# A linear-attention and expert kernel on one core: one normalisation step changes its engine, a bias product gets narrower, and the order of PE's transposes changes

## The chip, the cores and the metric

The kernel runs on one core of a Trainium2 chip. The metric is the device time of one execution in microseconds (us), the median of the runs. The engines are PE (TensorE), DVE (VectorE), ACT (ScalarE), POOL (GpSimd) and SP (SyncE, which issues transfers). Each runs its own list of instructions in order and waits for the others through semaphores.

## What is computed

One block of a network over 4096 tokens of 256 features: gated linear attention with 16 heads, then a mixture of 8 experts of which each token uses two. Everything is float32.

```python
h = _layernorm(x) * (1 + ca) + sa
x = x + ga * attention(h)
h = _layernorm(x) * (1 + cb) + sb
x = x + gb * experts(h)

# attention
q, k, v = h @ Wq, h @ Wk, h @ Wv              # 16 heads of 16
gk = log_sigmoid(h @ Wgk1 @ Wgk2 + bgk2) / 16
state = state * exp(gk_t) + outer(v_t, k_t)   # token after token
out_t = state @ q_t
out = (_layernorm(out) * gamma + beta) * silu(h @ Wg)
return out @ Wout

# experts
scores = h @ Wr + br                          # top 2 of 8, softmax over the two
y_e = gelu(h @ W1[e] + b1[e]) @ W2[e] + b2[e]
```

## The kernel before

The attention part goes over 32 blocks of 128 tokens, the expert part over up to 72 tiles of 128 rows. The list of every engine is written by hand: `walk` calls the engine's `step(s, u, front, back, finish, route)` for s = -1 to 33. One call is named a turn below. A turn works on four blocks at once: `front` makes the projections, gates and decays of block f = s + 1; `back` makes scores, outputs and the new state of block s; `finish` normalises the output of block s - 1, projects it (y), adds the residual (x1) and normalises that; `route` picks the experts of block s - 2 and sends its rows to DRAM. `nextx` (part of front) normalises x of block s + 2. u and v = 1 - u choose between double buffers. The turns 4 to 29 stand in a hardware loop of 13 rounds with two turns each (L421); the others are written out.

The names used later:

- `st_x`, `mv_x`: statistics of the next x (DVE L815, L816); ACT makes 1/sqrt in column 2 (L696, L697, semaphore x_scale); then POOL writes `xn` = (x - mean) * scale (L592, in `norm_x_end`, semaphore xn_ready). PE transposes xn into `p_tr` (L1240); ACT scales that into `hT` and its rounded copy `hT_hi`; DVE makes the rest `hT_lo` (L881).
- `p_gz`: PE projects hT on the gate weights (L1190) and adds the gate's bias with a product of `ones_r` and `zb_r` (L1191). zb_r has 128 partitions, of which two hold the bias in two parts and the others zeros.
- scores(0), scores(1): PE products of 32-row slices of qkT and `qbd` into `p_s` (L1140); DVE masks each half into `am` (mask(0) and mask(1), L875, tile w_hi in the profile). `qbd` is made by POOL (L611) from qkT, which ACT copies (L756).
- outputs: PE products into `p_o`; ACT copies them to `oT`; PE transposes oT back (L1251, semaphore ot_ready); DVE multiplies by e_pos into `o_tok` (L976) and takes its statistics (L982, L994).
- x1: DVE adds y and the residual (L919), takes statistics (L925, L934); ACT makes the scale; DVE normalises into `rows` (`standardise`, L821, semaphore xn2_ready); PE transposes rows into `p_v` (L1256, semaphore x2T_ready); ACT scales that into `h2T` for the router in the next turn.
- route: top two (L909, L922), `hot` (L929), gap_e (ACT L761), weights (L939 to L949), ranks (PE products of before_b and ones_b with hot into p_cum, L1247), slots (L971), pos (L991), and POOL's two indirect transfers (L647).
- state: DVE adds into state_sum (L967), POOL scales twice (L637, L639).

The products of PE that share a line number (L1105, L1124) come from two helpers, `mm` and `transposes`, and are told apart by tile.

Of the kernel before, what the change touches and what calls it, by code (L numbers as in the profile page):

```python
# [22 lines left out]
F32 = mybir.dt.float32  # L23
F32R = mybir.dt.float32r
# [3 lines left out]
ALU = mybir.AluOpType  # L28
# [3 lines left out]
P = 128  # L32
# [6 lines left out]
def build(nc, x, Wq, Wk, Wv, Wg, Wgk1, Wgk2, bgk2, gamma, beta, Wout, W1, b1, W2, b2, Wr, br, cond, wmod, out):  # L39
    _, T, D = x.shape  # L40
# [21 lines left out]
    with ExitStack() as ctx:  # L62
        places = {}

        def sb(name, shape, dt=F32):
            places[name] = (nc.sbuf_base + ALIGN - 1) // ALIGN * ALIGN
            return ctx.enter_context(nc.sbuf_tensor(name, shape, dt, align_bytes=ALIGN))
# [34 lines left out]
                        for i in range(2))  # L102
        wout = sb("wout", [P, KD, D])
        wgk1 = sb("wgk1", [P, KD, RANK])

        zb_r = sb("zb_r", [P, D], F32R)
        wr = sb("wr", [P, KD, E])
        gam = sb("gam", [P, D])
        bet = sb("bet", [P, D])
# [437 lines left out]
        def _(pool):  # L547
# [32 lines left out]
            order.then(nc.gpsimd.tensor_copy(pad_rows[:, ID:ID + 1], ids[:, NC:NC + 1]))  # L580
            nc.gpsimd.memset(one_e[:], 1.0)
            nc.gpsimd.memset(eps[:], EPS)
            order.then(nc.gpsimd.memset(state[:], 0.0))
            for r in rows:
                nc.gpsimd.memset(r[:], 0.0)
            nc.gpsimd.tensor_copy(zb_r[:], state[:])
            nc.gpsimd.memset(vbd[:], 0.0).then_inc(consts_made, 1)
            pool.wait_ge(consts_made, 1)

            def norm_x_end(n, u):  # L590
                wait_apart(pool, *([] if isinstance(n, int) and n < 2 else [(xT_ready, n - 1)]), (x_scale, n + 1))
                nc.gpsimd.tensor_scalar(xn[u][:], x_in[u][:], mv_x[:, 0:1], mv_x[:, 2:3],  # L592
                                        ALU.subtract, ALU.mult).then_inc(xn_ready, 1)

            norm_x_end(0, 0)

            for n, (w, w_r, hi_r) in enumerate(((wqk, wqk_r, wqk_hi_r), (wv, wv_r, wv_hi_r))):
                pool.wait_ge(w_hi_made, n + 1)
# [2 lines left out]

            def step(s, u, front, back, finish, route):
                f, v = s + 1, 1 - u
                nextx = front and not (isinstance(s, int) and s + 2 >= NC)
                if nextx:
                    norm_x_end(s + 2, u)
                if front:

                    pool.wait_ge(qkT_taken, f + 1)
# [190 lines left out]
        def _(dve):  # L800
# [22 lines left out]
            def norm_x(n, u):  # L823
                ln.begin(n)
                if isinstance(n, int):
                    dve.wait_ge(xin_loaded[u], 16 * (n // 2 + 1))
                else:
                    dve.wait_ge(xin_loaded[u], (n - u) * 8 + 16)
                after(dve, xn_ready, n)
                statistics(ln, x_in[u][:], st_x, mv_x, x_stats)  # L830

            norm_x(0, 0)
            dve.wait_ge(mod_ready, 1)
            V.tensor_copy(b1_col[:], p_tr[:, 0:E * KF])
            setup.then(V.tensor_copy(mods[:], p_tr[:, E * KF:E * KF + 8]))
# [11 lines left out]

            dve.wait_ge(gate_w_loaded, 16 * 4)
            setup.then(V.tensor_copy(zb_hi, zb))
            setup.then(V.tensor_copy(zb_r[0:2, :], zb))  # L850
            setup.then(V.tensor_scalar(zb_hi, zb_r[0:2, :].bitcast(F32), ident[0:2, 1:2], None, ALU.mult))
            V.tensor_tensor(zb_r[0:2, :], zb, zb_hi, ALU.subtract).then_inc(gate_split, 1)
            for n, (w, at) in enumerate(((wgz[:, :, 0:D], slice(0, D)),
                                         (p_a[0].rearrange("p (j n) -> p j n", j=KD), slice(D, 2 * D)))):
                dve.wait_ge(gate_hi_made, n + 1)
# [6 lines left out]
            def step(s, u, front, back, finish, route):  # L862
# [69 lines left out]
                if finish:  # L932
                    yo.sync(apart=True)
                    V.bn_aggr(mv_1[:, 0:2], st_1[:]).then_inc(x1_stats, 1)  # L934
                if route:

                    dve.wait_ge(gap_exp, r + 1)
                    dve.wait_ge(hot_ready, r + 1)
                    ro.mark(V.tensor_scalar(wt[:, 0:1], gap_e[:], 1.0, None, ALU.add))  # L939
                    V.scalar_tensor_tensor(out=wt_a[:], in0=hot[:, 1, :], scalar=gap_e[:, 0:1], in1=hot[:, 0, :],  # L940
                                           op0=ALU.mult, op1=ALU.add)
                    ro.sync()
                    ro.mark(V.reciprocal(wt[:, 1:2], wt[:, 0:1]))
# [159 lines left out]
        def _(pe):  # L1103
# [23 lines left out]
            def step(s, u, front, back, finish, route):  # L1127
# [59 lines left out]
                if front:  # L1187
                    pe.wait_ge(hT_hi_ready, f + 1)
                    after(pe, silu_ready, f)
                    project(p_gz[:], wgz_hi_r, wgz_r, False)  # L1190
                    mm(p_gz[:, D:2 * D], ones_r[:], zb_r[:], False, True).then_inc(gz_ready, 1)  # L1191
                if back:
                    scores(1)
                if front:
# [42 lines left out]
                if nextx:  # L1237
                    pe.wait_ge(xn_ready, s + 3)
                    after(pe, score_taken, s - 1)
                    transposes(p_tr, xn[u], KD, xT_ready)  # L1240
                if route:
                    pe.wait_ge(hot_ready, s - 1)
                    if front:
                        pe.wait_ge(e_ready, f + 1)
                    for n, counts in enumerate((before_b, ones_b)):
                        for k in range(TOP):
                            last = mm(p_cum[:, n * E:(n + 1) * E], counts[:], hot[:, k, :], k == 0, k == TOP - 1)  # L1247
                    last.then_inc(rank_ready, 1)
                if back:
                    pe.wait_ge(oT_taken, s + 1)  # L1250
                    transposes(p_o[:, D:2 * D], oT, KD, ot_ready)  # L1251
                if finish:
                    pe.wait_ge(xn2_ready, s)
                    if front:
                        pe.wait_ge(vn_ready, f + 1)
                    transposes(p_v[:, D:2 * D], rows[v], KD, x2T_ready)  # L1256

            walk(pe, step)

# [70 lines left out]
```

## Time and profile before

| | us |
|---|---|
| median of 3 runs (932.05 to 932.66) | 932.64 |
| the profiled execution | 932.05 |
| its span from first to last instruction | 930.3 |
| PE busy | 864.3 |
| DVE busy | 587.1 |
| ACT busy | 469.5 |
| POOL busy | 448.5 |

The attention part lasts until about 440 us of the span, then tables are made and rows wait for transfers until about 457 us, and the expert part fills the rest. In the attention part the turns follow each other every 12 us or so. The profile shows for each instruction its start, its length, and, where its engine stood idle before it, for how long and for which instruction of another engine it waited. The lengths of neighbours overlap, as each engine starts an instruction before the last one has drained; the distance between two starts is what an instruction costs its engine. The chain of waits follows the end of the program back from instruction to instruction.

### The profile page before, as it was taken

Reading aid. Unit: us, or ns where it says so; the run is one execution under the profiler, and the core shown is the slowest. Engines: PE = TensorE matmul, PEld = TensorE weight load, DVE = VectorE, ACT = ScalarE, POOL = GpSimd, SP = SyncE. Lnnn points to the kernel's source line nnn. Section 1 sums busy time; section 2 is a strip of 40 time slices with the busy share of each in tenths; the row PEclk is TensorE's granted clock in tenths of the full one; section 3 lists DMA queues with packets and bytes.
Section 4 is the critical chain, followed back from the end, with each engine's and each line's share of the span. In section 5 each row is a group of like instructions: output and inputs, shape, how many; then the busy total and the mean of one; then the engine's idle time right before and its main releaser. Section 6 shows DMA issues by size and latency. Waiting matters only on the chain.

```text
span 930.3 us, 24611 instructions
## 1 busy us (share of the span) xinstructions
PE 864.3 (93%) x6743; PEld 753.4 (81%) x6744; DVE 587.1 (63%) x1446; ACT 469.5 (50%) x1425; POOL 448.5 (48%) x452
## 2 busy tenths in 40 slices
PE   5699999999999999996299999999999999999994
PEld 4477777877777777774299999999999999999994
DVE  2568777777777777774544646565474555654743
ACT  1466666666666666662054444444435344444341
POOL 3357766766676676662024343433343343334342
PEclk9999999999999999995599999999999999999997
DMA  6921111111111111111562222222222222222221
GB/s 230 381 83 59 53 52 58 58 58 58 52 52 52 57 52 52 58 48 42 175 212 44 40 41 41 41 41 41 41 39 43 35 45 36 41 40 44 38 39 24
DMA packets 51449, 62.64 MB, mean 67 GB/s; under 512 B 6274, under 2 KB 46932, under 8 KB 51284
## 3 DMA queue, kind: packets, MB, share of 16 engines
q1 hardware_dynamic: 38548, 44.36, 14.9%
q0 software_dynamic: 12864, 17.83, 11.1%
q8 instruction: 17, 0.28, 0.1%
q14 instruction: 20, 0.16, 0.1%
HBM read 38.91 MB, written 23.27 MB: 67 GB/s over the span
## 4 chain that ended last, share of the span: by engine, by line
PE 77%; DVE 9%; issue 6%; DVEq 2%; ACT 2%; DMA 1%; SPq 1%; POOL 0%; ACTq 0%; POOLq 0%
PE p_s L1105 26%; PE p_qk L1105 11%; PE p_gz L1105 10%; PE p_v L1105 9%; PE p_cum L1105 8%; PE p_o L1105 6%; PE p_tr L1105 2%; DVE w_hi L875 2%; PE p_tr L1285 1%; PE p_o L1124 1%; PE p_qk L1124 1%; DVE rows L821 1%; DMA w_all<-in_L_wmod_dram 1%; DVE host_s_r L1089 1%; PE p_v L1124 1%
## 5 line engine op out<-in xcount | busy, mean ns | idle before, releaser
L667 POOL DMA_INDIRECT out_dram<-x,tok x68 | 166.9, 2454 | 312.1 <-DVE x L1082 296.4
L686 ACT ACTIVATE h2T<-p_tr,mods 128x128 f32<-128x128 f32 x136 | 54.9, 454 | 259.3 <-PE p_tr L1285 259.3
L1105 PE MATMUL p_s<-w_all_r,host_s_r 128*128 x544 | 143.4, 406 | 2.9 <-DVE host_s_r L1089 2.9
L1105 PEld LDWEIGHTS p_s<-w_all_r,host_s_r 128*128 128x128 f32 x544 | 98.2, 191 | 21.0 <-issue 3.3
L647 POOL DMA_INDIRECT expert_rows<-rows,pos x64 | 65.6, 1025 | 49.3 <-issue 32.4
L875 DVE TENSOR_TENSOR w_hi<-p_s,upto 128x1024 f32<-128x1024 f32 x64 | 78.1, 1220 | 12.2 <-PE p_s L1105 12.2
L1078 DVE TENSOR_TENSOR ga<-p_s,b_all 128x256 f32<-128x256 f32 x68 | 28.8, 424 | 82.8 <-PE p_s L1105 82.6
L1105 PE MATMUL p_s<-w_all,qkT_both 32*128 32x256 f32 x512 | 73.8, 404 | 7.5 <-DVE w_hi L875 5.1
L1105 PE MATMUL p_qk<-h2T,host_x 128*128 128x128 f32 x544 | 68.3, 280 | 2.5 <-ACT h2T L686 1.0
L1105 PE MATMUL p_v<-h2T,host_x 128*128 128x128 f32 x544 | 67.0, 276 | 3.8 <-DVE qkT_both L1041 2.8
L592 POOL TENSOR_SCALAR host_n<-host_x,mv_x 128x256 f32<-128x256 f32 x32 | 39.1, 1223 | 63.8 <-ACT mv_x L697 63.8
L1105 PEld LDWEIGHTS p_qk<-h2T,host_x 128*128 128x128 f32 x544 | 65.4, 196 | 3.3 <-issue 3.2
L1105 PEld LDWEIGHTS p_v<-h2T,host_x 128*128 128x128 f32 x544 | 63.6, 192 | 5.2 <-issue 4.5
L1105 PEld LDWEIGHTS p_s<-w_all,qkT_both 32*128 32x128 f32 x512 | 46.7, 186 | 24.7 <-DVE w_hi L875 13.8
L1105 PE MATMUL p_cum<-h2T,qkT_both 128*128 128x128 f32 x544 | 66.3, 275 | 0.0
L1105 PE MATMUL p_gz<-h2T,qkT_both 128*128 128x128 f32 x544 | 66.3, 275 | 0.0
L1105 PEld LDWEIGHTS p_cum<-h2T,qkT_both 128*128 128x128 f32 x544 | 63.6, 192 | 0.0
L1105 PEld LDWEIGHTS p_gz<-h2T,qkT_both 128*128 128x128 f32 x544 | 63.5, 192 | 0.0
L1075 DVE CAST tok<-ln_host 128x1 uint32<-128x1 f32 x68 | 10.4, 153 | 78.6 <-issue 78.6
L1105 PE MATMUL p_gz<-w_r 128*128 128x512 f32 x128 | 45.4, 437 | 5.5 <-DVE w_hi_r L856 5.5
L1105 PE MATMUL p_qk<-w_r 128*128 128x512 f32 x128 | 43.3, 419 | 0.0
L1091 DVE TENSOR_TENSOR host_n_r<-host_n,host_s_r 128x1024 fp32r<-128x1024 f32 x34 | 41.7, 1225 | 1.2
(209 smaller groups left out, 1958.0 us busy)
## 6 DMA issues: line engine op xcount, KB each, us to landing
ln_host<-expert_rows SPq DMA_DIRECT2D x68, 136.0 KB, 2.1
host_x<-in_L_attn_x_dram SPq DMA_DIRECT2D x64, 128.0 KB, 2.1
w<-in_L_ffn_W_dram SPq DMA_DIRECT2D x8, 1024.0 KB, 11.8
w_all<-in_L_ffn_W_dram SPq DMA_DIRECT2D x8, 1024.0 KB, 12.3
out_dram<-x SPq DMA_DIRECT2D x32, 128.0 KB, 1.7
w_all<-in_L_wmod_dram SPq DMA_DIRECT2D x1, 1536.0 KB, 6.5
expert_rows<-pad_rows SPq DMA_DIRECT2D x8, 136.0 KB, 1.7
out_dram<-x,tok POOLq DMA_INDIRECT x68, 4.7
```

What stands on the lines that cost most here:

```text
L592: nc.gpsimd.tensor_scalar(xn[u][:], x_in[u][:], mv_x[:, 0:1], mv_x[:, 2:3], ALU.subtract, ALU.mult).then_inc(xn_ready, 1)
L647: nc.gpsimd.indirect_dma_start(out=scratch, out_offset=bass.IndirectOffsetOnAxis(ap=pos[u][:, j:j + 1], axis=0), in_=rows[u][:], in_offset ...
L667: nc.gpsimd.indirect_dma_start(out=out, out_offset=bass.IndirectOffsetOnAxis(ap=tok[u][:, 0:1], axis=0), in_=y_out[u][:], in_offset=None, ...
L686: last = A.activation(dst[:, j, :], src[:, j * P:(j + 1) * P], ACT.Identity, scale=mods[:, which + 2 + j:which + 3 + j], bias=mods[:, whic ...
L821: return V.tensor_scalar(dst, src, mv[:, 0:1], mv[:, 2:3], ALU.subtract, ALU.mult)
L875: V.tensor_tensor(am[:, 2 * j:2 * j + 2, :].rearrange("p g (h t) -> p (g h) t", t=P), p_s[:].rearrange("p (h t) -> p h t", t=P), upto[:].u ...
L1075: V.tensor_copy(tok[u][:], xs[slot][:, ID:ID + 1]).then_inc(m_tok, 1)
L1078: V.tensor_tensor(y_lo[:], p_a[u][:, D:2 * D], b2_all[:, bass.ds(e * D, D)], ALU.add).then_inc(m_y_lo, 1)
L1089: V.tensor_copy(act_hi_r, act[1 - u]).then_inc(m_hi, 1)
L1091: V.tensor_tensor(act_r[1 - u], act[1 - u], act_hi_r.bitcast(F32), ALU.subtract).then_inc(m_lo, 1)
L1105: return nc.tensor.matmul(dst, lhsT, rhs, start=start, stop=stop, skip_group_check=True)
L1124: last = nc.tensor.transpose(dst[:, k * P:(k + 1) * P], src[:, k * P:(k + 1) * P], ident[:])
```

## The change

Three edits, all in the attention part.

1. `norm_x_end` moves from POOL to DVE. On POOL it stood first in each turn (and once ahead of the loop over turns); on DVE it stands behind L934 and ahead of the wait for gap_e. It is written with `standardise`, the helper that also makes L821. DVE's wait for xn_ready ahead of the statistics of x goes.
2. `zb_r` gets 2 partitions instead of 128, and the bias product takes 2 rows of `ones_r`. POOL's zeroing copy into it at the start goes, with the wait for its source.
3. On PE the transposes of the normalised x1 (`finish`) move from the end of the turn to directly behind the transposes of xn, ahead of the ranks and of the transposes of oT. They keep their waits.

```diff
-        zb_r = sb("zb_r", [P, D], F32R)
+        zb_r = sb("zb_r", [2, D], F32R)
...
-            order.then(nc.gpsimd.memset(state[:], 0.0))
+            nc.gpsimd.memset(state[:], 0.0)
             for r in rows:
                 nc.gpsimd.memset(r[:], 0.0)
-            nc.gpsimd.tensor_copy(zb_r[:], state[:])
...
-            def norm_x_end(n, u):
-                wait_apart(pool, *([] if isinstance(n, int) and n < 2 else [(xT_ready, n - 1)]), (x_scale, n + 1))
-                nc.gpsimd.tensor_scalar(xn[u][:], x_in[u][:], mv_x[:, 0:1], mv_x[:, 2:3],
-                                        ALU.subtract, ALU.mult).then_inc(xn_ready, 1)
-
-            norm_x_end(0, 0)
...
-                nextx = front and not (isinstance(s, int) and s + 2 >= NC)
-                if nextx:
-                    norm_x_end(s + 2, u)
...
-                after(dve, xn_ready, n)
                 statistics(ln, x_in[u][:], st_x, mv_x, x_stats)
 
+            def norm_x_end(n, u):
+                after(dve, xT_ready, n - 1)
+                standardise(xn[u][:], x_in[u][:], mv_x, n, x_scale).then_inc(xn_ready, 1)
+
             norm_x(0, 0)
+            norm_x_end(0, 0)
...
                     V.bn_aggr(mv_1[:, 0:2], st_1[:]).then_inc(x1_stats, 1)
+                if nextx:
+                    norm_x_end(s + 2, u)
                 if route:
...
-                    mm(p_gz[:, D:2 * D], ones_r[:], zb_r[:], False, True).then_inc(gz_ready, 1)
+                    mm(p_gz[:, D:2 * D], ones_r[0:2, :], zb_r[:], False, True).then_inc(gz_ready, 1)
...
                     transposes(p_tr, xn[u], KD, xT_ready)
+                if finish:
+                    pe.wait_ge(xn2_ready, s)
+                    if front:
+                        pe.wait_ge(vn_ready, f + 1)
+                    transposes(p_v[:, D:2 * D], rows[v], KD, x2T_ready)
                 if route:
...
-                if finish:
-                    pe.wait_ge(xn2_ready, s)
-                    if front:
-                        pe.wait_ge(vn_ready, f + 1)
-                    transposes(p_v[:, D:2 * D], rows[v], KD, x2T_ready)
```

The end of a turn on PE inside the loop, before. host_n is xn, host_o is oT, rows is the normalised x1, hot gives the ranks, and the next turn begins with p_s:

```order
L1105 MATMUL p_s<-w,w_all 128x128 x2
L1238 REGISTER_ALU
L1124 MATMUL p_tr<-ident,host_n 128x128 x2
L1105 MATMUL p_cum<-hot,before_b 128x8 x2
L1105 MATMUL p_cum<-hot,ones_b 128x8 x2
L1124 MATMUL p_o<-ident,host_o 128x128 x2
L1124 MATMUL p_v<-ident,rows 128x128 x2
L1105 MATMUL p_s<-w_all,qkT_both 128x256 x4
```

The same place of the changed kernel:

```order
L1099 MATMUL p_s<-w,w_all 128x128 x2
L1232 REGISTER_ALU
L1118 MATMUL p_tr<-ident,host_n 128x128 x2
L1118 MATMUL p_v<-ident,rows 128x128 x2
L1099 MATMUL p_cum<-hot,before_b 128x8 x2
L1099 MATMUL p_cum<-hot,ones_b 128x8 x2
L1118 MATMUL p_o<-ident,host_o 128x128 x2
L1099 MATMUL p_s<-w_all,qkT_both 128x256 x4
```

What moved: the transposes into p_v, from the last place of the turn to the one behind p_tr; ranks and oT are one place later.

The middle of a turn on DVE, before. top_i and hot belong to the router, x and st to x1, gap_e comes from ACT:

```order
L925 BN_STATS st<-x 128x6
L398 ISA
L929 TENSOR_TENSOR hot<-iota_e,top_i 128x16
L934 BN_AGGR mv<-st 128x2
L939 TENSOR_SCALAR wt<-gap_e 128x1
L940 SCALAR_TENSOR_TENSOR wt_a<-hot,gap_e 128x8
L398 REGISTER_ALU
L943 RECIPROCAL wt<-wt 128x1
```

The same place of the changed kernel:

```order
L917 BN_STATS st<-x 128x6
L397 ISA
L921 TENSOR_TENSOR hot<-iota_e,top_i 128x16
L926 BN_AGGR mv<-st 128x2
L809 TENSOR_SCALAR host_n<-host_x,mv_x 128x256
L933 TENSOR_SCALAR wt<-gap_e 128x1
L934 SCALAR_TENSOR_TENSOR wt_a<-hot,gap_e 128x8
L397 REGISTER_ALU
L937 RECIPROCAL wt<-wt 128x1
```

What moved: one operation on host_n (xn) has come in between the statistics of x1 and the user of gap_e. The line numbers are smaller by eight, as the edits above took lines out.

The beginning of a turn on POOL, before. host_n is xn, w_all is qbd, ln_host holds the scales of the output's normalisation:

```order
L592 TENSOR_SCALAR host_n<-host_x,mv_x 128x256
L609 REGISTER_ALU
L411 REGISTER_ALU
L611 TENSOR_TENSOR w_all<-qkT_both,own_pair 128x512
L619 TENSOR_TENSOR ln_host<-w,gam 128x256
L620 TENSOR_TENSOR ln_host<-w,bet 128x256
```

The same place of the changed kernel:

```order
L410 ISA
L599 TENSOR_TENSOR w_all<-qkT_both,own_pair 128x512
L607 TENSOR_TENSOR ln_host<-w,gam 128x256
L608 TENSOR_TENSOR ln_host<-w,bet 128x256
L611 COPY w<-w 128x8x2x16
```

What moved: the operation on host_n is gone and qbd is first.

## Rows read from the trace of the kernel before

**Rows 1.** Of the page, part 1: busy time, share, instructions.

```profile
PE 864.3 (93%) x6743; PEld 753.4 (81%) x6744; DVE 587.1 (63%) x1446; ACT 469.5 (50%) x1425; POOL 448.5 (48%) x452
```

**Rows 2.** Timeline of DVE, turn from 277 us: start, length, line, names, count, idle.

```profile
277.38 0.42 DVE L919 TENSOR_TENSOR x<-p_o,host_x 128x256 f32<-128x256 f32 x1 [1.15 <-PE p_o L1105]
...
278.38 0.18 DVE L934 BATCH_NORM_AGGREGATE mv<-st 128x2 f32<-128x6 f32 x1
279.34 0.15 DVE L939 TENSOR_SCALAR wt<-gap_e 128x1 f32<-128x1 f32 x1 [0.78 <-ACT gap_e L761]
...
280.50 0.49 DVE L821 TENSOR_SCALAR rows<-x,mv 128x256 f32<-128x256 f32 x1
...
281.32 0.41 DVE L976 TENSOR_TENSOR o_tok<-p_o,host_n 128x256 f32<-128x256 f32 x1
...
282.88 0.71 DVE L881 TENSOR_TENSOR w_r<-hT,w_r 128x256 fp32r<-128x256 f32 x1 [0.32 <-issue]
283.51 1.21 DVE L875 TENSOR_TENSOR w_hi<-p_s,upto 128x1024 f32<-128x1024 f32 x1
```

**Rows 3.** Timeline of PE, same turn.

```profile
280.49 0.38 PE L1124 MATMUL p_tr<-ident,host_n 128*128 128x128 f32 x2
280.70 0.20 PE L1105 MATMUL p_cum<-hot,before_b 128*128 128x8 bf16 x2
...
280.81 0.42 PE L1124 MATMUL p_o<-ident,host_o 128*128 128x128 f32 x2
281.06 0.42 PE L1124 MATMUL p_v<-ident,rows 128*128 128x128 f32 x2
281.62 1.13 PE L1105 MATMUL p_s<-w_all,qkT_both 32*128 32x256 f32 x8
...
284.21 0.28 PE L1105 MATMUL p_gz<-zb_r,ones_r 128*128 128x256 f32 x1
284.78 1.13 PE L1105 MATMUL p_s<-w_all,qkT_both 32*128 32x256 f32 x8 [0.29 <-DVE w_hi L875]
```

**Rows 4.** Timeline of POOL, two turns.

```profile
270.63 0.90 POOL L637 TENSOR_TENSOR w_all<-host_s,w 128x256 f32<-128x256 f32 x1
...
278.47 1.04 POOL L611 TENSOR_TENSOR w_all<-qkT_both,own_pair 128x512 f32<-128x512 f32 x1 [0.41 <-ACT qkT_both L756]
...
282.58 0.73 POOL L637 TENSOR_TENSOR w_all<-host_s,w 128x256 f32<-128x256 f32 x1
283.39 0.80 POOL L639 TENSOR_TENSOR host_s<-w_all,w 128x256 f32<-128x256 f32 x1
```

**Rows 5.** Timeline of DVE, the turn before.

```profile
265.44 0.42 DVE L919 TENSOR_TENSOR x<-p_o,host_x 128x256 f32<-128x256 f32 x1 [1.15 <-PE p_o L1105]
...
270.54 0.39 DVE L881 TENSOR_TENSOR w_r<-hT,w_r 128x256 fp32r<-128x256 f32 x1
270.85 1.22 DVE L875 TENSOR_TENSOR w_hi<-p_s,upto 128x1024 f32<-128x1024 f32 x1
```

**Rows 6.** Timeline of PE, the turn before.

```profile
272.29 0.92 PE L1105 MATMUL p_s<-w_all,qkT_both 32*128 32x256 f32 x6
```

**Rows 7.** Groups of instructions, 60 to 450 us: shapes, count, busy, mean ns, idle.

```profile
L881 DVE TENSOR_TENSOR w_r<-hT,w_r 128x256 fp32r<-128x256 f32 x29 | 15.8, 544 | 4.0 <-issue 3.9
```

**Rows 8.** Timeline of DVE, where POOL rests.

```profile
426.02 0.41 DVE L821 TENSOR_SCALAR rows<-x,mv 128x256 f32<-128x256 f32 x1
...
452.22 0.69 DVE L1041 COPY host_x<-w 128x1024 f32 x1 [2.44 <-issue]
```

**Rows 9.** Timeline of ACT at the start.

```profile
35.82 0.57 ACT L756 COPY qkT_both<-p_qk 128x512 f32<-128x512 f32 x1
```

**Rows 10.** Chain of waits at the start: start, length, what.

```profile
36.12 1.22 POOL host_n L592
37.34 1.02 POOL w_all L611
...
38.40 1.56 PE p_s L1105 x8
```

More of the change, by code:

```diff
@@ L849, in _ @@
             setup.then(V.tensor_copy(zb_hi, zb))
-            setup.then(V.tensor_copy(zb_r[0:2, :], zb))
-            setup.then(V.tensor_scalar(zb_hi, zb_r[0:2, :].bitcast(F32), ident[0:2, 1:2], None, ALU.mult))
-            V.tensor_tensor(zb_r[0:2, :], zb, zb_hi, ALU.subtract).then_inc(gate_split, 1)
+            setup.then(V.tensor_copy(zb_r[:], zb))
+            setup.then(V.tensor_scalar(zb_hi, zb_r[:].bitcast(F32), ident[0:2, 1:2], None, ALU.mult))
+            V.tensor_tensor(zb_r[:], zb, zb_hi, ALU.subtract).then_inc(gate_split, 1)
             for n, (w, at) in enumerate(((wgz[:, :, 0:D], slice(0, D)),
```

## The prediction, made before the changed kernel was run

> **What bounds the kernel now.** The page comes first: PE is busy for 93% of the span, DVE for 63%, POOL for 48% [rows 1]. A PE at 93% suggests that only PE's work counts. The chain of waits says otherwise for the attention part: in each turn it leaves PE after the output projection, runs through DVE for some 7 us, and comes back to PE at the second set of scores. So the timelines of one turn have to be read side by side.
>
> One loop body holds two turns, and they differ. In the turn from 277 us DVE makes x1 (L919) at 277.38, works down to L934 at 278.38, and then stands idle for 0.78 us until ScalarE has made gap_e (L939 at 279.34). It goes on to the normalisation of x1 (L821, 280.50 to 280.99), o_tok (L976, 281.32), hT_lo (L881, 282.88) and mask(0) (L875, 283.51 to 284.72) [rows 2]. PE starts scores(1) at 284.78, 0.06 us after that mask, having stood idle for 0.29 us [rows 3]. So DVE's list sets this turn. In the turn before, mask(0) starts at 270.85 and ends at 272.07 [rows 5], and PE starts scores(1) at 272.29 [rows 6], straight behind its own work: there PE sets the pace, but with mask(0) only some 0.15 us early. A delay of DVE counts nearly whole in both turns.
>
> **What sits in the shadow.** POOL's work meets DVE's at one place. L881 takes 0.39 us where it starts at 270.54, just before POOL's L637 (270.63), and that L637 then takes 0.90 us [rows 4, 5]. It takes 0.71 us where it starts at 282.88 in the middle of L637, which began at 282.58 and takes 0.73; L881 then ends at 283.59, 0.28 us behind L637's end at 283.31 [rows 2, 4]. So of the two the later one waits. The mean of 544 ns over 29 lies between the two kinds [rows 7]. The rest of PE's order in front of the next turn is short: transposes of xn to p_tr 280.49, ranks 280.70, transposes of oT 280.81, transposes of the normalised x1 (below: x2T) 281.06, scores(0) of the next turn 281.62 [rows 3].
>
> **The change, part by part.**
>
> *The normalisation of the next x goes from POOL to DVE.* POOL loses an operation of 1.22 us per turn [rows 10]; its successor L611 starts at 278.47 because ScalarE made qkT so late (the idle time in its row names L756), so in the steady loop nothing of POOL's comes sooner [rows 4]. DVE gains one 128x256 TENSOR_SCALAR, the form of L821: 0.41 us without POOL beside it, 0.49 with [rows 2, 8]. It stands between L934 and L939, in the idle 0.78 us. L934 ends at 278.56; with 0.1 to 0.3 us for two waits (the 0.32 us ahead of L881 is the nearest row [rows 2]) it ends by 279.1 to 279.35, and L939 starts at 279.34 anyway. I take nothing, for 30 turns; the upper bound is some 0.2 us a turn, 6 us. The cover is ScalarE's way from L934 to gap_e: without it 0.41 us a turn would be paid. The removed wait on xn_ready ahead of L815 was long satisfied: nothing.
>
> *The same at the start.* In the first turn POOL's L592 runs from 36.12 to 37.34, then L611 until 38.36, then PE starts scores(0) at 38.40 [rows 10]. But qkT was there at 35.82 + 0.57 = 36.39 [rows 9]. Without L592 the L611 starts about 36.45 and scores(0) at 37.5: a gain of 0.9 us, once. Scores(0) takes 1.56 us there and 1.13 later [rows 3, 10], so PE runs slower in this stretch; if the shorter idle time spares it that, up to 1.5 us more comes back. I take 0.9. The dropped POOL copy into zb_r precedes a wait for a load and is worth nothing.
>
> *The bias product has 2 rows instead of 128.* The row of it (0.28 us long, one per turn) [rows 3] is set by its 256 columns, which stay. The nearest rows with few partitions are the 32-row scores: 8 pieces of 256 columns in 1.13 us, 0.14 us each, overlapped in part [rows 3]. So it costs between nothing and -0.14 us a turn; where mask(0) is what PE waits for, it gives nothing at all. I take 0. What would speak for a gain is a rule of the Trainium skill (TensorE: Matmul & The Clock Gate, "What a matmul computes" and Part 3): the row count of the stationary operand does not set its loading time, but matmuls on different 32-row groups can run side by side. By it some 0.1 us per turn would be saved at the next scores(1), 3 us in all, if PE set the pace there.
>
> *PE's order: x2T moves ahead of the ranks and oT.* This is the large term. x2T needs L821, which ends at 280.99; PE is done with p_tr at 280.70 and used to fill the time with the ranks (0.11 us) and oT (0.25 us from start to start). x2T starts at about 281.06, as now, so nothing is gained for ScalarE, whose next use of it comes behind hT and hT_hi anyway. But ranks start at 281.31 and oT at 281.42, ending at 281.84 instead of 281.23. PE itself reaches scores(0) later by 0.11 + 0.25 = 0.36 us. DVE's o_tok, now at 281.32, waits for oT and starts at about 281.87: +0.55 us, and all of DVE's list behind it.
>
> Now the two turns. **The turn before (272 us kind):** L881 comes at 270.54 + 0.55 = 271.09. L637, no longer held, runs from 270.63 to 271.36 and L881 falls behind it: it ends at 271.36 + 0.28 = 271.64 instead of 270.93. mask(0) moves by the same 0.71 us to 271.56 and ends at 272.78; scores(1) starts at 272.84 instead of 272.29: **+0.55 us**. **The turn from 277 us:** L881 comes at 283.43, 0.04 us behind the start of L639 (283.39, 0.73 us if it is not held). It ends at 283.39 + 0.73 + 0.28 = 284.40 instead of 283.59, and since mask(0) sets scores(1) there: **+0.81 us**. If L881 wins that race instead it ends at 283.82, and the turn costs +0.23 us. I take 0.81, because PE's start of x2T from standstill can only be later than from a running queue.
>
> The hardware loop runs 13 times, so 13 turns are of the second kind; the other 17 of the 30 turns that have both front and finish are of the first. Sum: 17 x 0.55 + 13 x 0.81 = 9.4 + 10.5 = 19.9 us. The last turn with oT work has x2T early and pays only the order, 0.25 us. Less 0.9 us at the start: +19.2 us. The expert part has none of the changed code. The profiled execution took 932.05 us (span 930.3); 932.05 + 19.2 = 951.3, and the median of the runs is 0.6 us above it at most: **951.5 us**.
>
> **The rivals.**
>
> *L881 wins the port in the loop-end turn.* 13 x (0.81 - 0.23) = 7.5 us less: 944. For it: the margin is 0.04 us. Chance 0.14.
>
> *PE's own delay is all that shows.* If DVE's list catches up, the price is 0.36 us x 30 - 0.9 and perhaps the slow stretch at the start: 940 to 942. Against it: mask(0) is the last wait in every second turn. Chance 0.12.
>
> *DVE pays more.* The new instruction overruns the idle 0.78 us by 0.2 (+6), or L881 falls behind L639 in the first kind of turn too (it would have to come 0.35 us later than computed; +0.8 x 17 at most). 957 to 965. Chance 0.10.
>
> *The new DVE instruction waits for POOL.* L611 runs from 278.47 to 279.51 over the very gap [rows 4]. If the new instruction had to wait for its end as L881 does for L637's, it would end at 279.51 + 0.28 = 279.79 and L939 would start 0.45 us late, 30 times: +13.5, 965. The Trainium skill (SBUF — State Buffer, "SBUF: two separate sides") states such a lock between DVE and GpSimd for DVE operations with two SBUF inputs or in a 2-port mode. For the first kind the trace agrees (L881, above). Against the second: L821 has one SBUF tensor, runs while POOL is busy and takes 0.49 instead of 0.41 us; and its 0.41 us for 256 elements is no doubled rate, as a copy of 1024 takes 0.69 [rows 2, 8]. Chance 0.05.
>
> *Faster.* xn2 is ready when PE gets there, so x2T stands nobody up, and the narrow bias product saves its 0.14 us in each of 31 turns: -4.3 - 0.9, 927; the slow stretch spared makes it 925.5. It decides if L821 ends before p_tr's transposes do, that is if the 0.3 us between 280.70 and 280.99 vanish. Both ends hang on the same y: counted from L919's start at 277.38 PE needs 3.3 us to the end of p_tr and DVE 3.6 to the end of L821, so I see nothing that closes it. Chance 0.08. *No change*: the early part cancels a small delay, 932. Chance 0.06.
>
> **How the numbers follow.** Forecast 0.45, then 0.14, 0.12, 0.10, 0.05 on the slower side: slower 0.86, same 0.06, faster 0.08 (0.2%, 1.9 us, is what a measurement can tell from no change). The range goes from PE's delay alone to the new instruction's overrun: 940 to 958. It leaves out faster and same (0.14) and the far end.
>
> **What would show it.** After the change PE's x2T should carry an idle time of about 0.3 us put down to DVE L821's line; oT's transposes should come last; o_tok should start with an idle time on PE; L881 should take about 0.55 us in one turn and 0.97 in the other; scores(1) should wait for mask(0) in both; two turns together should last 25.8 us instead of 24.4 (11.94 from x1 to x1 [rows 2, 5] and 12.49 from scores(1) to scores(1) [rows 3, 6]). The idle time ahead of gap_e's user should shrink without L939 moving against L934. If x2T has no idle time, or o_tok starts as early behind L821 as now, the forecast is wrong at its largest term; if L881 stays at 0.4 us in the loop-end turn, the first rival holds.

## The result and the profile after

| | us |
|---|---|
| median after (956.02 to 960.76) | 957.57 |
| median before, run beside it (932.05 to 933.23) | 932.65 |
| ratio, with its 95% interval | 1.0271 [1.0245, 1.0299] |
| the profiled execution after, its span | 960.28, 958.1 |

The change costs 24.9 us, where 18.9 us were forecast (951.5 against 932.6). The time lies within the range of 940 to 958, 0.4 us under its upper end; the profiled execution lies above it.

Of the page after, part 1 (engines: busy time, share, instructions) and the first line of part 4 (the chain of waits by engine):

```profile
PE 877.5 (92%) x6743; PEld 751.3 (78%) x6744; DVE 626.1 (65%) x1478; ACT 473.4 (49%) x1425; POOL 403.7 (42%) x419
...
PE 70%; DVE 13%; issue 10%; DVEq 2%; ACT 2%; DMA 1%; SPq 1%; POOL 0%; ACTq 0%; POOLq 0%
```

DVE has gained 39.0 us of busy time against [rows 1]. The moved operation runs 32 times; at 0.41 us each that would be 13 us. POOL, which lost it, appears with 0% in the chain. A reader who stops there would acquit POOL. The timelines say otherwise.

DVE after, the turn whose x1 starts at 267.63 (start, length, what, and in brackets the idle time before it). It is a turn at the end of a loop body, so it answers to [rows 2]:

```profile
267.63 0.42 DVE L911 TENSOR_TENSOR x<-p_o,host_x 128x256 f32<-128x256 f32 x1 [1.16 <-PE p_o L1099]
...
268.63 0.18 DVE L926 BATCH_NORM_AGGREGATE mv<-st 128x2 f32<-128x6 f32 x1
268.74 1.17 DVE L809 TENSOR_SCALAR host_n<-host_x,mv_x 128x256 f32<-128x256 f32 x1
269.83 0.14 DVE L933 TENSOR_SCALAR wt<-gap_e 128x1 f32<-128x1 f32 x1
...
270.89 0.57 DVE L809 TENSOR_SCALAR rows<-x,mv 128x256 f32<-128x256 f32 x1
...
272.07 0.17 DVE L965 TENSOR_TENSOR slots<-p_cum,slots 128x16 f32<-128x16 f32 x1 [0.28 <-PE p_cum L1099]
272.35 0.42 DVE L970 TENSOR_TENSOR o_tok<-p_o,host_n 128x256 f32<-128x256 f32 x1
...
273.95 0.93 DVE L873 TENSOR_TENSOR w_r<-hT,w_r 128x256 fp32r<-128x256 f32 x1 [0.32 <-issue]
274.80 1.21 DVE L867 TENSOR_TENSOR w_hi<-p_s,upto 128x1024 f32<-128x1024 f32 x1
```

POOL after, the same turn, answering to [rows 4]:

```profile
268.73 1.04 POOL L599 TENSOR_TENSOR w_all<-qkT_both,own_pair 128x512 f32<-128x512 f32 x1 [3.57 <-ACT qkT_both L744]
270.58 0.73 POOL L607 TENSOR_TENSOR ln_host<-w,gam 128x256 f32<-128x256 f32 x1 [0.82 <-DVE w L940]
...
273.05 0.73 POOL L625 TENSOR_TENSOR w_all<-host_s,w 128x256 f32<-128x256 f32 x1
273.86 0.74 POOL L627 TENSOR_TENSOR host_s<-w_all,w 128x256 f32<-128x256 f32 x1
```

PE after, the same turn, answering to [rows 3]:

```profile
270.73 0.38 PE L1118 MATMUL p_tr<-ident,host_n 128*128 128x128 f32 x2
271.51 0.44 PE L1118 MATMUL p_v<-ident,rows 128*128 128x128 f32 x2 [0.40 <-DVE rows L809]
271.79 0.20 PE L1099 MATMUL p_cum<-hot,before_b 128*128 128x8 bf16 x2
...
271.89 0.42 PE L1118 MATMUL p_o<-ident,host_o 128*128 128x128 f32 x2
...
274.93 0.73 PE L1099 MATMUL p_gz<-w_r 128*128 128x512 f32 x2 [0.43 <-DVE w_r L873]
275.59 0.38 PE L1099 MATMUL p_gz<-zb_r,ones_r 2*128 2x256 f32 x1
276.06 1.13 PE L1099 MATMUL p_s<-w_all,qkT_both 32*128 32x256 f32 x8
```

Three things are to be seen.

**The forecast delay is there.** x2T waits 0.40 us on PE for DVE's `rows`, oT comes last, o_tok follows it, and hT_lo (L873) comes behind the start of POOL's second state scaling (L627, 273.86 to 274.60). It ends at 274.88, 0.28 us behind that end, as L881 did before.

**The moved operation is 1.17 us long.** It starts at 268.74, 0.01 us behind POOL's qbd (L599, 268.73 to 269.77), and ends at 269.91. The user of gap_e (L933) has no idle time left ahead of it and starts 2.20 us behind x1; before it was 1.96 us. DVE appears busy, not idle. The experiments below show that the added length is a wait for POOL.

**The chain of waits shows the same hole under another name.** In this stretch of it (start, length, what), 0.81 us of "issue" stand between hot and gap_e's user, where DVE has an operation at work all the time:

```profile
268.44 0.14 DVE hot L921
268.80 0.81 issue
269.65 0.18 issue
269.83 0.14 DVE wt L933
```

The turns, each read from x1's start to the next, with the places in them counted from x1 (first the ordinary turn, then the one that ends a loop body):

| | before | after |
|---|---|---|
| gap_e's user | +1.96 | +2.20 |
| o_tok | +3.94 | +4.72 |
| hT_lo, start and (length) | +5.10 (0.39), +5.49 (0.70) | +5.93 (0.51), +6.31 (0.93) |
| mask(0) | +5.41, +6.12 | +6.37, +7.17 |
| scores(1) | +6.85, +7.38 | +7.63, +8.43 |
| whole turn | 11.95, 12.49 | 12.73, 13.54 |

From the first x1 to the 29th, the steady part, it is 341.6 us before and 365.6 us after: +24.0 us. The spans of the two profiled executions differ by 27.8 us; the rest is 1.6 us ahead of the first x1, 2.1 us from the 29th x1 to the last, and 0.1 us behind it. The medians differ by 24.9 us: the profiled execution after is 2.7 us above its median, the one before 0.6 us below.

### The profile page after: what moved, and what is told of

Its sections match the earlier page's. It is cut to its first block, busy times and chain, and to the rows that moved or that the text cites. A ratio compares the mean times of both kernels' runs of the same rounds, so it can differ in the third digit from the quotient of the medians.

```text
span 958.1 us, 24566 instructions
## 1 busy us (share of the span) xinstructions
PE 877.5 (92%) x6743; PEld 751.3 (78%) x6744; DVE 626.1 (65%) x1478; ACT 473.4 (49%) x1425; POOL 403.7 (42%) x419
## 4 chain that ended last, share of the span: by engine, by line
PE 70%; DVE 13%; issue 10%; DVEq 2%; ACT 2%; DMA 1%; SPq 1%; POOL 0%; ACTq 0%; POOLq 0%
PE p_s L1099 24%; PE p_qk L1099 11%; PE p_gz L1099 10%; PE p_v L1099 9%; PE p_cum L1099 6%; PE p_o L1099 4%; PE p_tr L1099 2%; DVE rows L809 2%; DVE w_hi L867 2%; PE p_o L1118 2%; PE p_v L1118 1%; PE p_tr L1279 1%; DMA w_all<-in_L_wmod_dram 1%; DVE o_tok L970 1%; DVE host_s_r L1083 1%
## 5 line engine op out<-in xcount | busy, mean ns | idle before, releaser
L599 POOL TENSOR_TENSOR w_all<-qkT_both,own_pair 128x512 f32<-128x512 f32 x32 | 33.2, 1037 | 139.0 <-ACT qkT_both L744 139.0
L1099 PEld LDWEIGHTS p_s<-w_all,qkT_both 32*128 32x128 f32 x512 | 44.5, 186 | 17.9 <-DVE w_hi L867 8.4
L723 ACT ACTIVATE host_s<-p_gz 128x512 f32<-128x512 f32 x32 | 19.1, 598 | 54.6 <-PE p_gz L1099 54.6
L1099 PEld LDWEIGHTS p_gz<-w_r 128*128 128x128 f32 x128 | 21.3, 194 | 30.8 <-DVE w_r L873 10.6
```

The costliest lines, as they stand in the source:

```text
L599: nc.gpsimd.tensor_tensor(qbd, qkT[v][:, 0:KD, :].unsqueeze(2).to_broadcast([P, KD, 2, P]), own_pair[:].unsqueeze(1).unsqueeze(3).to_broad ...
L723: gate.then(A.activation(gz_e, p_gz[:], ACT.Abs))
L1099: return nc.tensor.matmul(dst, lhsT, rhs, start=start, stop=stop, skip_group_check=True)
```

## The experiments

Each kernel is the one from before with the edit shown, except order_norm and after_norm_early, which start from the changed kernel. "Steady part" is the distance from the first x1 to the 29th in its profiled execution.

| kernel | median us | ratio to before, 95% | steady part us |
|---|---|---|---|
| before | 932.65 | | 341.6 |
| after | 957.57 | 1.0271 [1.0245, 1.0299] | 365.6 |
| order_only | 949.58 | 1.0179 [1.0156, 1.0202] | 359.5 |
| norm_only | 938.51 | 1.0056 [1.0035, 1.0077] | 347.5 |
| bias_only | 930.23 | 0.9970 [0.9959, 0.9981] | 339.9 |
| norm_early | 932.04 | 0.9992 [0.9979, 1.0005] | 341.5 |
| qbd_waits | 946.57 | 1.0154 [1.0131, 1.0177] | 355.7 |
| wait_only | 950.27 | 1.0194 [1.0171, 1.0216] | 359.1 |
| order_norm | 957.92 | 1.0270 [1.0248, 1.0293] | 365.5 |
| order_late_state | 943.11 | 1.0103 [1.0083, 1.0123] | 351.5 |
| after_norm_early | 953.15 | 1.0201 [1.0178, 1.0224] | 359.5 |
| late_state | 928.80 | 0.9952 [0.9937, 0.9967] | 337.8 |
| early_bias | 929.00 | 0.9947 [0.9929, 0.9966] | 340.0 |
| early_bias_late_state | 926.34 | 0.9938 [0.9918, 0.9959] | 336.2 |

### Each part alone

**PE's order alone.**

```diff
                     transposes(p_tr, xn[u], KD, xT_ready)
+                if finish:
+                    pe.wait_ge(xn2_ready, s)
+                    if front:
+                        pe.wait_ge(vn_ready, f + 1)
+                    transposes(p_v[:, D:2 * D], rows[v], KD, x2T_ready)
                 if route:
...
-                if finish:
-                    pe.wait_ge(xn2_ready, s)
...
-                    transposes(p_v[:, D:2 * D], rows[v], KD, x2T_ready)
```

> The kernel before with PE's new order alone (the transposes of the normalised x1 ahead of ranks and oT). Theory of the prediction: o_tok comes 0.55 us later, hT_lo then waits for POOL's state scaling, and scores(1) moves by 0.55 us in 17 turns and by 0.81 us in 13: +19.9 us, 952.5. Rival, the order costs only PE's own 0.36 us a turn: +11, 943. Rival, the order is the whole of the change's price: +25, 957.

Measured 949.58 us, +1.8%. The turns take 12.49 and 13.30 us, that is +0.54 and +0.81 (25.8 us for two, as forecast), o_tok stands at +4.49 (+0.55), and hT_lo takes 0.51 and 0.93 us. The order alone explains 17.9 of the 24.0 us of the steady part.

**The normalisation on DVE alone**, in the place where the change puts it (the minus lines are POOL's, the plus lines DVE's; `norm_x_end` itself moves and DVE's wait for xn_ready goes, as in the change).

```diff
-                if nextx:
-                    norm_x_end(s + 2, u)
...
                     V.bn_aggr(mv_1[:, 0:2], st_1[:]).then_inc(x1_stats, 1)
+                if nextx:
+                    norm_x_end(s + 2, u)
                 if route:
```

> The kernel before with the normalisation of the next x on DVE, at the place of the changed kernel, and nothing else. Theory of the port (formed after the changed kernel's trace): the new instruction starts just behind POOL's qbd and ends 0.14 us behind it, 1.17 us long instead of 0.41, so the user of gap_e is 0.24 us late in every turn. Through DVE's list that is +0.24 us in 13 turns and, less 0.15 us of PE's slack, about +0.1 to +0.2 us in the 17 others: +5 to +7 us, 938 to 940; if hT_lo then also falls behind POOL's state scaling in the 17, +0.8 us there: +16, 949. Theory of the prediction, the instruction is hidden in the idle 0.78 us: 0, 932.

Measured 938.51 us, +0.56%, so the operation isn't hidden. DVE and then POOL in one turn of this kernel:

```profile
269.20 0.18 DVE L928 BATCH_NORM_AGGREGATE mv<-st 128x2 f32<-128x6 f32 x1
269.31 1.18 DVE L811 TENSOR_SCALAR host_n<-host_x,mv_x 128x256 f32<-128x256 f32 x1
270.41 0.14 DVE L935 TENSOR_SCALAR wt<-gap_e 128x1 f32<-128x1 f32 x1
...
271.47 0.57 DVE L811 TENSOR_SCALAR rows<-x,mv 128x256 f32<-128x256 f32 x1
```

```profile
269.31 1.03 POOL L601 TENSOR_TENSOR w_all<-qkT_both,own_pair 128x512 f32<-128x512 f32 x1 [3.58 <-ACT qkT_both L746]
271.16 0.73 POOL L609 TENSOR_TENSOR ln_host<-w,gam 128x256 f32<-128x256 f32 x1 [0.82 <-DVE w L942]
```

The operation ends at 270.49, 0.15 us behind POOL's qbd. Each turn is 0.24 or 0.21 us longer, 5.9 us over the steady part. In the ordinary turn 0.1 to 0.2 us was expected, because PE had 0.15 us to spare; but PE's own list moved as well (the bias product from +6.64 to +6.88), and the whole 0.24 us counts. There is no order change in this kernel, so the two costs are separate, and they add: 17.9 + 5.9 = 23.8, against 24.0 in the full change.

**The narrow bias product alone**, with POOL's zeroing copy gone as in the change.

```diff
-        zb_r = sb("zb_r", [P, D], F32R)
+        zb_r = sb("zb_r", [2, D], F32R)
...
-                    mm(p_gz[:, D:2 * D], ones_r[:], zb_r[:], False, True).then_inc(gz_ready, 1)
+                    mm(p_gz[:, D:2 * D], ones_r[0:2, :], zb_r[:], False, True).then_inc(gz_ready, 1)
```

> The kernel before with the two-row bias product alone. The prediction: nothing to -0.14 us a turn, 928 to 932.6. Rival, formed after the changed kernel's trace, where the product takes 0.38 us instead of 0.28 and stands 0.1 us further off on both sides: changing the number of rows between two products costs PE time, +0.2 us in the 17 turns in which PE sets the pace, +3 to +4 us, 936; nothing in the others, where PE waits for the mask.

Measured 930.23 us, -0.3%. PE in an ordinary turn:

```profile
272.16 0.38 PE L1104 MATMUL p_gz<-zb_r,ones_r 2*128 2x256 f32 x1
272.16 1.13 PE L1104 MATMUL p_s<-w_all,qkT_both 32*128 32x256 f32 x8
```

The product is longer than before, 0.38 against 0.28 us [rows 3], and yet it saves time, since scores(1) begins in the same moment. An ordinary turn is 0.10 us shorter (11.85). The loop-end turn stays at 12.48: there mask(0) sets scores(1), and PE's saving has no user.

**Order and normalisation without the narrow product.** Here zb_r keeps its 128 partitions in the changed kernel.

> The changed kernel without the two-row bias product. If the costs of the two other edits add up turn by turn (0.79 us in the 17 turns, 1.03 us in the 13) and the bias product's gain is lost where PE waits for the mask, this is the changed kernel within 1.5 us: 956 to 959. If the bias product still gives its 2.3 us in the changed kernel: 960.

Measured 957.92 us; the steady part is 365.5 us and that of the full change 365.6. In the changed kernel mask(0) sets every turn, and the narrow product is worth nothing.

### Is it POOL's qbd that the new operation waits for?

**The same operation at another place on DVE**, ahead of x1, where POOL rests.

```diff
                     V.max(top[:], score[:]).then_inc(top_ready, 1)
+                if nextx:
+                    norm_x_end(s + 2, u)
                 if finish:
```

> The kernel before with the normalisation of the next x on DVE, but placed behind the router's top two, where DVE waits for y for over 1 us and POOL is idle. Theory of the port: 0.41 us long, hidden, 0 us in the loop; at the start POOL's qbd comes up to 0.9 us sooner: 931 to 933. Rival, DVE is slowed by the added instruction wherever it stands (0.2 us a turn or more): 938 or above.

Measured 932.04 us, no different from before. The operation takes 0.41 us, and the turns 11.94 and 12.50. So it is not DVE's extra work that costs, but where it stands:

```profile
264.00 0.41 DVE L811 TENSOR_SCALAR host_n<-host_x,mv_x 128x256 f32<-128x256 f32 x1 [0.52 <-ACT mv_x L687]
264.65 0.42 DVE L915 TENSOR_TENSOR x<-p_o,host_x 128x256 f32<-128x256 f32 x1 [0.23 <-PE p_o L1101]
...
266.61 0.15 DVE L935 TENSOR_SCALAR wt<-gap_e 128x1 f32<-128x1 f32 x1 [0.78 <-ACT gap_e L751]
```

**The operation where the change puts it, and POOL's qbd behind it.**

```diff
+                if front and not (isinstance(s, int) and s + 2 >= NC):
+                    pool.wait_ge(xn_ready, s + 3)
                 if front:
```

> The kernel norm_only, in which POOL besides waits for the normalised next x before it starts qbd, so that the two no longer run together. It has one more wait than norm_only and the same DVE list. Theory of the port: the DVE instruction is 0.41 us long again, gap_e's user is on time, qbd comes 0.5 us later than before but still over 1 us ahead of scores(0), which needs it: 0 us in the loop, 931 to 933. Rival, the instruction is long at that place for a reason of DVE's own (its waits, or the two statistics ahead of it): as norm_only, 938.5, or above.

The local claim held and the time did not: 946.57 us. DVE, then POOL:

```profile
273.54 0.41 DVE L813 TENSOR_SCALAR host_n<-host_x,mv_x 128x256 f32<-128x256 f32 x1
274.40 0.15 DVE L937 TENSOR_SCALAR wt<-gap_e 128x1 f32<-128x1 f32 x1 [0.45 <-ACT gap_e L753]
274.47 0.80 DVE L938 SCALAR_TENSOR_TENSOR wt_a<-hot,gap_e 128x8 f32<-128x8 bf16 x1
```

```profile
274.21 1.04 POOL L603 TENSOR_TENSOR w_all<-qkT_both,own_pair 128x512 f32<-128x512 f32 x1 [4.25 <-DVE host_n L813]
```

The operation is back at 0.41 us, and gap_e's user is on time. But qbd now lies over wt_a, an operation on 8 elements, which takes 0.80 us here (0.6 to 0.8 in the turns of this kernel) instead of 0.22 and ends at 275.27, with qbd's end at 275.25. The collision was moved from one DVE instruction to the next one, 0.5 to 0.6 us per turn. The 128x1 operation between them started while qbd ran and took its usual 0.15 us, so the form of the DVE instruction decides.

**The whole change with the operation at the early place.**

> The changed kernel with its new DVE instruction moved from the gap ahead of gap_e's user to the place behind the router's top two. The three edits stay. Theory: the 0.24 us a turn of the collision with qbd go, the price of PE's order stays, the bias product's gain stays hidden behind the mask: 949 to 951. Rival, the parts are not separate and the changed kernel's price comes back elsewhere: 954 or above.

Measured 953.15 us, 4.4 us less than the change. The steady part is 359.5 us, as that of the order alone. The median is 3.6 us above order_only's; it lies between what was expected and what the rival said. In the profiled executions the whole difference of the two, 4.3 us of span, lies outside the steady part: the first x1 starts at 60.0 us instead of 57.9, with a granted clock of 0.56 instead of 0.80 from 40 to 47 us, and the three turns behind the 29th x1 take 2.3 us more. What makes a start fall so is not settled, and what makes the last turns longer was not looked into.

### What does the order cost by?

**Only the wait moves**, and x2T stays last.

```diff
                     transposes(p_tr, xn[u], KD, xT_ready)
+                if finish:
+                    pe.wait_ge(xn2_ready, s)
                 if route:
```

> The kernel before with its own order on PE, where PE only waits for the normalised x1 one step sooner, ahead of the ranks. This is the wait of the changed order without the 0.25 us of transposes in front of oT: ranks and oT come 0.33 us later, o_tok by about 0.28 us. Theory of the prediction, the later of hT_lo and POOL's state scaling waits for the other: in the 17 turns hT_lo falls behind the scaling and costs the full +0.55 us, in the 13 at the loop's end it stays behind the same instruction as before and costs 0 to 0.05 us: +10 us, 942. Rival, the delay passes through DVE's list as it is: +0.13 us in the 17 (0.28 less PE's slack of 0.15) and +0.28 us in the 13: +6, 938.

Measured 950.27 us, the full price of the order, far above both expectations. o_tok is only 0.28 us later than before, the wait itself. DVE and then POOL show how 0.28 us grow to 0.55:

```profile
266.03 0.42 DVE L976 TENSOR_TENSOR o_tok<-p_o,host_n 128x256 f32<-128x256 f32 x1
266.37 0.57 DVE L979 TENSOR_TENSOR pick<-hot,slots 128x16 f32<-128x16 bf16 x1
...
267.89 0.92 DVE L881 TENSOR_TENSOR w_r<-hT,w_r 128x256 fp32r<-128x256 f32 x1 [0.32 <-issue]
```

```profile
266.30 0.61 POOL L627 TENSOR_TENSOR w<-w_all,own 128x256 f32<-128x256 f32 x1
266.99 0.73 POOL L637 TENSOR_TENSOR w_all<-host_s,w 128x256 f32<-128x256 f32 x1
267.79 0.73 POOL L639 TENSOR_TENSOR host_s<-w_all,w 128x256 f32<-128x256 f32 x1
```

pick (L979) now starts behind POOL's L627 and takes 0.57 us, ending at 266.94 with L627's end at 266.91. Before it took 0.29 us, and that already held a wait, for the end of L623 at 269.97:

```profile
269.71 0.29 DVE L979 TENSOR_TENSOR pick<-hot,slots 128x16 f32<-128x16 bf16 x1
```

```profile
269.58 0.39 POOL L623 COPY w<-w 128x256 f32<-128x256 f32 x1
```

Where POOL rests, pick takes 0.17 to 0.18 us. So hT_lo comes as late as in order_only, and behind L639 again. In this kernel a delay of DVE either falls into a gap of POOL's or is rounded up to the end of POOL's next instruction.

**The order, with POOL's state scaling behind hT_lo**, so that hT_lo has nothing to fall behind.

```diff
                     pool.wait_ge(u_taken, s + 1)
+                    if not (isinstance(s, int) and s + 2 >= NC):
+                        pool.wait_ge(hT_lo_ready, s + 3)
                     nc.gpsimd.tensor_tensor(state_end[:], state_sum[:], decay[u][:], ALU.mult).then_inc(state_end_ready, 1)
```

> order_only, in which POOL besides holds its state scaling back until hT_lo of the next block is done. The late ranks and oT stay; only the collision of hT_lo with the scaling goes. Theory: of order_only's price per turn, 0.82 us in the 13 loop-end turns and 0.55 us in the 17 others, the collision is 0.54 and 0.12 us: -9 us against order_only, 940.5. Rival, the late oT alone makes the price and the collision adds nothing: 949 to 950.

Measured 943.11 us, 6.5 us less than the order alone. hT_lo takes 0.39 and 0.43 us, as expected. The first multiplication of the output's normalisation (L890) now collides with the moved scaling and takes 0.95 us, where in order_only it takes 0.47 us:

```profile
276.45 0.39 DVE L883 TENSOR_TENSOR w_r<-hT,w_r 128x256 fp32r<-128x256 f32 x1
276.76 1.22 DVE L877 TENSOR_TENSOR w_hi<-p_s,upto 128x1024 f32<-128x1024 f32 x1
277.90 0.95 DVE L890 SCALAR_TENSOR_TENSOR host_o<-o_tok,mv_o,ln_host 128x256 f32<-128x256 f32 x1
```

That costs the turn nothing here: the ordinary turn is at 12.36 us and the loop-end one at 12.81, and each has gained what its scores(1) gained, 0.13 and 0.49 us, close to the 0.12 and 0.54 that were expected. The steady part falls by 8.0 us; that the median falls by 6.5 only lies outside it.

### What is left to gain

**The same wait on POOL, with PE's order as it was.**

> The kernel before with POOL's state scaling held back until hT_lo of the next block is done, and nothing else. Theory: hT_lo takes 0.4 instead of 0.7 us in the 13 loop-end turns, of which PE takes up 0.2 to 0.3 us; nothing in the others, where hT_lo was in front already: -3 us, 929.5. Rival, the gain of early_bias_late_state came from its other two parts: 932.5.

Measured 928.80 us, -0.48%. The loop-end turn falls from 12.49 to 12.21, the ordinary one stays: before the change, too, 13 turns paid for hT_lo behind L637 (0.70 us in [rows 2]).

**The two parts that don't hurt**: the normalisation on DVE at the early place, and the narrow product.

> early_bias_late_state without the held state scaling: normalisation on DVE behind the router's top two, and the two-row bias product. Theory: the sum of norm_early (-0.5) and bias_only (-2.3): 929 to 930.5. If the held scaling made the whole gain of early_bias_late_state: 932.

Measured 929.00 us, with turns of 11.84 and 12.49.

**Both together.**

> A try at a faster version: normalisation on DVE behind the router's top two (as norm_early), the two-row bias product, and POOL's state scaling held until hT_lo of the next block is done, so that hT_lo no longer waits for POOL. Theory of the port: bias -2 us, and hT_lo 0.3 us sooner in the 13 loop-end turns, of which 0.2 us reach scores(1): -4.5 us, 928. Rival, the scaling moved on top of the output's normalisation gives it all back (mask(1) 0.1 to 0.3 us late in every turn): 931 to 936.

Measured 926.34 us, 0.62% below before [0.41, 0.82] and the lowest median here, though its interval overlaps those of late_state and early_bias: turns of 11.84 and 12.22, and the shortest steady part. It keeps two of the three edits of the change, moves one of them and leaves PE's order alone.

## Why the prediction was right, and where it was wrong

**What bounds the turn** held. PE's busy time rose by 13 us and its share fell from 93% to 92%, while the turns grew by 0.8 to 1.0 us; the time was lost on DVE's list.

**The order, +0.55 and +0.81 us a turn** held, and this was the large term. order_only gives +0.54 and +0.81. The race with its margin of 0.04 us went as taken: hT_lo falls behind L639. Over the steady part that makes 18.5 us (16 x 0.55 + 12 x 0.81), and 17.9 were measured. The count of turns was slightly off. The prediction gave +0.81 us to 13 turns; only the 12 at which the loop goes round pay it. The turn ahead of the loop, as long as they before (12.50 us), grows by 0.03 us only, and the last turn of the loop is an ordinary one (11.94 us before, 12.50 with the order). Another detail was off as well. The idle time on DVE stands ahead of slots (L965, 0.28 us), not of o_tok, because the ranks too are behind x2T. And wait_only shows what the working did not: the places of the ranks and oT need not change; the wait alone would have cost as much.

**The new operation on DVE, "I take nothing"**, is the step that failed. It costs 0.24 us in an ordinary turn and 0.21 in the other, 5.9 us. That is the size that "DVE pays more" gave (an overrun of 0.2, chance 0.10), and the mechanism of the rival with chance 0.05, the wait for POOL's qbd. Neither had it whole. So that the time still fell into the range is in part luck: the upper end had been set by an overrun with another cause. The rival put the start of gap_e's user 0.45 us late, since it took the 0.28 us by which L881 outlasts POOL's operation. This form outlasts it by 0.14 us, and its successor starts 0.08 us before it ends: 268.73 + 1.04 + 0.14 - 0.08 = 269.83, where 269.59 would have been in time.

**The misread row.** The prediction said that POOL's work meets DVE's at one place. In its own trace they met at four at least: hT_lo behind L637, pick behind L623, L888 (271.98 to 272.63, 0.28 us behind the end of L639), and L821. The last is the row that spoke against that rival. L821 with 0.49 instead of 0.41 us was taken as an operation that runs beside POOL with a small loss [rows 2, 8]. It starts at 280.50 and ends at 280.99; in the trace of before POOL's L619 runs from 280.11 to 280.84 and ends 0.15 us ahead of it. It was the same wait, nearly over when it began. In norm_only it takes 0.57 us (271.47 to 272.04), and again ends 0.15 us behind POOL's operation (L609, 271.16 to 271.89). The other argument, that 0.41 us for 256 elements is no doubled rate, did not exclude it either. The lock that the Trainium skill states (SBUF — State Buffer, "SBUF: two separate sides") agrees with these rows: whichever starts first keeps the other out until it ends. Of DVE's operations the page names those with two inputs in SBUF, as hT_lo, pick and wt_a are, and those in a mode that uses two ports. By these words the normalisations, which read one tensor, could only be of the second kind. Their 0.41 us, as against 0.42 us for x1 with its two tensors, shows no faster mode. That they wait for POOL is measured; why this form does is open.

**The bias product, 0 within 0 to -0.14** held. It is -0.10 us where PE sets the pace and 0 where mask(0) does: the two cases that the working set apart. The 0.10 us also agree with the rule that the prediction took from the Trainium skill (TensorE: Matmul & The Clock Gate, Part 3), that matmuls on different 32-row groups can run side by side; the other rule it names there, on the loading time, stands in Part 2 of that page. In the full change only the second case is left.

**The start, -0.9 us** came out as a shorter step and hardly as time. From the end of ScalarE's qkT to scores(0) it is 2.01 us before (36.39 to 38.40) and 1.24 us both after (37.41 to 38.65) and in norm_only (37.88 to 39.12), 0.77 us less. But qkT itself came later in these executions, as it also did in kernels whose start is untouched (in late_state it ended at 37.64), so scores(0) was no earlier. Among the kernels with a granted clock of 1.00 from 40 to 47 us, the first x1 comes at 57.4 to 57.7 us with the operation on POOL and at 56.8 to 57.3 with it on DVE, some 0.5 us sooner. In norm_early even that was gone by the last x1 (435.09 us, 435.04 before). In the profiled execution of the change the first x1 comes at 59.65, against 58.01 before. Of these 1.6 us 0.25 are there at scores(0). The stretch from 40 to 47 us shows where the rest comes from (start:end, length, PE's busy time and its matmuls, granted clock, DMA share, GB/s). Before:

```profile
40.00:47.00 7.00, 7.00 (x33) 0.83 1.05 383
```

After:

```profile
40.00:47.00 7.00, 7.00 (x22) 0.52 1.05 382
```

norm_only:

```profile
40.00:47.00 7.00, 6.91 (x41) 1.00 1.06 385
```

At 0.52 PE works through some 96% of these 7 us at the lower of its two levels (1.2 instead of 2.4 GHz), and gets 22 matmuls done, where before it gets 33 and norm_only 41. Over the kernels here the first x1 lies anywhere from 56.8 to 60.0 us. The prediction had named the slow stretch as something that might be spared; it might also grow.

**Sum.** In the steady part 18.5 us were forecast for the order and 17.9 measured, and 5.9 us were measured for the new operation, where none was taken; with nothing for the bias that is 23.8 of the 24.0 us. Outside the steady part the prediction had -0.9 us for the start, and the profiled executions have +1.6 us there and +2.1 us in the turns behind the 29th x1. How this divides over the other executions, whose median is 2.7 us lower, no trace shows.

## What to carry to other kernels

When an operation moves to DVE, lay its start and end over POOL's list, not only over DVE's idle time: a gap that is long enough for DVE may be fully covered by POOL. And before a row is used as the price of an operation "beside" another engine's, compare its end with the ends of that engine's instructions; a distance between the two that stays the same while the starts differ points to a wait, and the length then only tells how much of the other was left. Where an engine's list is in order, a wait that is moved forward delays all that it passes, and each engine further on may round that delay up.

## What the runs showed of the hardware

The wait of DVE for POOL is recorded as length. Rows of DVE that stretch end at a fixed distance behind POOL's end: 0.28 us for hT_lo (128x256, two operands in SBUF), 0.14 to 0.16 us for the normalisations (128x256), 0.01 to 0.05 us for wt_a and pick (8 and 16 elements).

Not every form takes part. In the same turns o_tok (one operand in PSUM, 0.42 us), the statistics (0.41) and the mask (1.21) keep their lengths beside POOL, and so did the 128x1 operation in qbd_waits.

The number of partitions is no protection. At the start of the changed kernel a copy of 2 partitions took 2.31 us behind a POOL instruction that had begun 0.18 us before it; the same copy takes 0.28 us in norm_only, where it starts 0.02 us ahead of that instruction. DVE, then POOL, after:

```profile
23.97 2.31 DVE L841 COPY host_o<-host_o 2x256 f32<-2x256 f32 x1
26.32 1.23 DVE L842 CAST zb_r<-host_o 2x256 fp32r<-2x256 f32 x1
```

```profile
23.79 2.35 POOL L590 TENSOR_TENSOR w_hi_r<-w_hi,w_r 128x1024 fp32r<-128x1024 f32 x1 [16.54 <-ACT w_r L708]
26.10 1.30 POOL L590 TENSOR_TENSOR w_r<-w,w_r 128x512 fp32r<-128x512 f32 x1
```

A product of two rows takes longer by itself than one of 128 rows (0.38 against 0.28 us), and costs its queue 0.10 us less, as the next products on 32 rows begin with it.
